# Two heads scored ahead of the loop inside FF2, class values computed in two parts, SyncE's order changed

### What is the reference?

```python
h = wavelet_tokens(x)                              # (8, 256, 256), B = 8 images
h = concat([cls_tok, h], axis=1)                   # S = 257 tokens, D = 256
def attn(h):                                       # L = 4 layers, H = 16 heads of 64
    for i in range(4):
        q, k, val = split(h @ W_qkv[i], 3)
        kr = r @ W_r[i]
        AC = einsum('bqhd,bkhd->bhqk', q + u, k)
        BD = einsum('bqhd,khd->bhqk', q + v, kr)
        prob = softmax((AC + BD) / 8)
        vec = einsum('bhqk,bkhd->bqhd', prob, val)
        h = layer_norm(h + vec @ W_o[i], ln1_g[i], ln1_b[i])
        ff = relu(h @ W_ff1[i] + b_ff1[i]) @ W_ff2[i] + b_ff2[i]
        h = layer_norm(ff, ln2_g[i], ln2_b[i])
    return h
h = h + attn(layernorm(h))
h = h + experts(layernorm(h))                      # 8 experts in 4 groups, one group chosen
```

### What was edited?

The next image's first two heads are scored, minimised and exponentiated before its iteration begins: the first head's scores stand in FF2 behind two chunks of its second group, the second head's in front of FF2's last chunks; VectorE takes their minima around the class queries, and ScalarE their exponentials in front of FF2's squares. The head loop then works two heads ahead with scores, minima and exponentials, transposes the head of its own number, and the order behind it is another: the last sums are inverted within the loop, and the key transposes stand in front of the second value product (in the last layer of the first too). Class values come in two parts, those of images 0 to 6 in a layer's first iteration and that of image 7 in its second. SyncE stores them in each of the two, in front of the query and key stacks, and loads the class block behind the first stack. GpSimd's second norm has one schedule in all iterations. The second square's sum is moved behind both copies of FF2's output.

```diff
--- before.py
+++ after.py
@@ -1478,6 +1478,12 @@
         chunk_at = lambda s: s // 2 + NP * (s % 2)
+        FIRST_IMAGES = slice(0, B - 1)
+        LAST_IMAGE = slice(B - 1, B)
+        class_images = lambda l, b: slice(0, B) if l == 0 else (FIRST_IMAGES, LAST_IMAGE)[b]
+        class_count = lambda l, b: 2 if l == 0 else 4 * l + 2 * b
+        class_due = lambda l, b: l > 0 and b < 2
+        AHEAD = 2
...
@@ -1513,11 +1519,13 @@
-            def store_vcls(atl):
-                hold(vcls_lo, atl(2, 2))
+            def store_vcls(l, b):
+                hold(vcls_lo, class_count(l, b))
+                images = class_images(l, b)
                 for copy, t in enumerate((0, 0, 1)):
-                    sp.dma_start(vbd_diagonal(io["vbd"], copy), vcl[:, t, :].rearrange("b (h d) -> b h d", h=H)).then_inc(vbd_out, 16)
+                    sp.dma_start(vbd_diagonal(io["vbd"], copy)[images],
+                                 vcl[0:images.stop - images.start, t, :].rearrange("b (h d) -> b h d", h=H)).then_inc(vbd_out, 16)
...
@@ -1607,15 +1615,19 @@
                     load_w("w_r_in", C_R, C_1, l + 1)
+                if class_due(l, b):
+                    store_vcls(l, b)
                 if kind.next and not kind.closing:
                     stack(at1, 0)
+                if kind.entry:
+                    load_vbd(at.g)
                 if kind.ln2 and not kind.routes:
...
                     stack(at1, 0)
-                if kind.entry:
-                    store_vcls(At(sp, l))
-                    load_vbd(at.g)
+                first_chunks = 4 if kind.entry else 0
+                for c in range(first_chunks):
+                    store_chunk(c)
                 if kind.next:
...
@@ -1623,11 +1635,11 @@
                         load_w("w_qk_in", c, c + 2 * HD, l + 1)
-                late = max(len(plan) - 3, 0)
-                for c in range(late):
-                    store_chunk(c)
+                late = max(len(plan) - (6 if kind.entry else 3), 0)
+                for c in range(first_chunks, late):
                     if c == 0 and kind.routes:
                         load_route_rows(b - 1)
+                    store_chunk(c)
                 if kind is FINAL:
...
@@ -1863,12 +1869,13 @@
-            def class_v():
+            def class_v(l, b):
+                images = class_images(l, b)
                 for half in range(2):
...
                     for i, (k, (a, m)) in enumerate((k, t) for k in range(KC) for t in TERMS):
-                        r_ = mm(bank[6 + half][0:B, :], hcls[:, m, k, :], w_part(W, a, c0 + k * 3 * HD, c0 + k * 3 * HD + 512),
+                        r_ = mm(bank[6 + half][0:images.stop - images.start, :], hcls[:, m, k, images], w_part(W, a, c0 + k * 3 * HD, c0 + k * 3 * HD + 512),
                                start=i == 0, stop=i == 5)
...
@@ -1884,6 +1891,16 @@
                 mm(bank[bk][:, 0:S], mean_w[:, :], t1[:, :], start=True, stop=True).then_inc(done, 1)
+            def scores(at, h):
+                if h in (0, NP):
+                    pe.wait_ge(stack_in[h // NP], at(192, 192))
+                for qt in range(QT):
+                    if h:
+                        pe.wait_ge(s_ok, at(32, 2 * h + qt - 1))
+                    q = qs[:, h, qt * P:(qt + 1) * P]
+                    mm(bank[qt][:, 0:S], q, kh[:, h, :], start=True, stop=False)
+                    mm(bank[qt][:, 0:S], q, kl[:, h, :], start=False, stop=True).then_inc(s_done, 1)
...
@@ -1915,6 +1932,20 @@
                 project_v(first, u)
+            pe.wait_ge(v_lo, 4)
+            for h in range(AHEAD):
+                scores(first, h)
+            def values_free(at, atl, l, b, kind):
+                pe.wait_ge(pc_lo, at(1, 1))
+                if kind.routes and b >= 2:
+                    pe.wait_ge(r.slot_ok, b - 1)
+                if kind.ln2:
+                    pe.wait_ge(vy_ok, at(1, 0))
+                if kind.closing:
+                    pe.wait_ge(cc_ok, atl(1, 1))
+                if class_due(l, b):
+                    pe.wait_ge(vcls_lo, class_count(l, b))
...
@@ -1930,14 +1961,8 @@
                 for h in range(H):
-                    if h in (0, NP):
-                        pe.wait_ge(stack_in[h // NP], at(192, 192))
-                    for qt in range(QT):
-                        if h:
-                            pe.wait_ge(s_ok, at(32, 2 * h + qt - 1))
-                        q = qs[:, h, qt * P:(qt + 1) * P]
-                        mm(bank[qt][:, 0:S], q, kh[:, h, :], start=True, stop=False)
-                        mm(bank[qt][:, 0:S], q, kl[:, h, :], start=False, stop=True).then_inc(s_done, 1)
+                    if h + AHEAD < H:
+                        scores(at, h + AHEAD)
                     if h == 0 and kind.ln2:
...
@@ -1954,10 +1979,15 @@
                         variance(sum2_ok, at(1, 0), 7, var2_done)
-                    if h == 2 and kind.routes and b >= 2:
+                    if h == 1 and kind.routes and b >= 2:
                         pe.wait_ge(r.xt_lo, b - 1)
-                    if h:
-                        transposes(at, h - 1)
+                    if h < H - 1:
+                        transposes(at, h)
+                    if h == H - 2:
+                        if not kind.routes:
+                            values_free(at, atl, l, b, kind)
+                            pv(at, 0)
+                        transposes(at, H - 1)
                     if kind.routes and b >= 2 and h == 4:
...
@@ -1975,31 +2005,25 @@
                         position_term(atl)
-                    if h == NP + 1 and kind.entry:
-                        pe.wait_ge(hcls_ok, atl(8, 0))
+                    if h == 5 and class_due(l, b):
+                        pe.wait_ge(hcls_ok, 8 * l - 1 + b)
+                        pe.wait_ge(vy_ok, at(1, 0))
                         pe.wait_ge(pc_lo, at(1, 1))
-                        class_v()
-                pe.wait_ge(pc_lo, at(1, 1))
-                if kind.routes and b >= 2:
-                    pe.wait_ge(r.slot_ok, b - 1)
-                if kind.ln2:
-                    pe.wait_ge(vy_ok, at(1, 0))
-                if kind.closing:
-                    pe.wait_ge(cc_ok, atl(1, 1))
-                if kind.entry:
-                    pe.wait_ge(vcls_lo, atl(2, 2))
-                pv(at, 0)
-                transposes(at, H - 1)
-                pe.wait_ge(s_ok, at(32, 32))
-                pv(at, 1)
+                        class_v(l, b)
+                if kind.next:
+                    pe.wait_ge(q_ok, at1(8, 8))
                 pe.wait_ge(ecol_ok, at(8, 8))
...
                     r_.then_inc(key_done, 1)
+                if kind.routes:
+                    values_free(at, atl, l, b, kind)
+                    pv(at, 0)
+                pe.wait_ge(s_ok, at(32, 32))
+                pv(at, 1)
...
@@ -2071,7 +2095,12 @@
                 for m_, cs in ((0, range(FC - 2)), (1, range(FC - 2)), (0, range(FC - 2, FC)), (1, range(FC - 2, FC))):
+                    if kind.next and m_ == 0 and cs.stop == FC:
+                        scores(at1, 1)
                     for c in cs:
+                        if kind.next and m_ == 1 and c == 2:
+                            pe.wait_ge(v_lo, at1(4, 4))
+                            scores(at1, 0)
                         if m_ == 0:
...
@@ -2148,6 +2178,21 @@
                 act.activation(pt[:, h, 0, :, 0:IMG], bank[2 + h % 2][:, :].rearrange("p (k s) -> p k s", k=QT), ACT.Copy).then_inc(p_hi, 1)
+            def exponentials(at, h):
+                for qt in range(QT):
+                    act.wait_ge(s_ok, at(32, 2 * h + qt + 1))
+                    act.activation(E[:, h % EB, qt, :], E[:, h % EB, qt, :], ACT.Exp, bias=nb[:, 2 * h + qt:2 * h + qt + 1],
+                                   scale=-1.0, accum_out=sums[:, qt, h:h + 1]).then_inc(e_ok, 1)
+            def class_column(at, h):
+                act.wait_ge(e_ok, at(32, 2 * h + 2))
+                both = E[:, (h - 1) % EB:(h - 1) % EB + 2, :, CLS].rearrange("p b k -> p k b").unsqueeze(2).broadcast_to([P, QT, 3, 2])
+                first, i = class_row(h - h % 4, 0), (h - 1) % 4
+                act.activation(ecol[:, :, first:first + 12].rearrange("p k (c i) -> p k c i", i=4)[:, :, :, i:i + 2], both, ACT.Copy).then_inc(ecol_ok, 1)
+            for h in range(AHEAD):
+                exponentials(first, h)
...
@@ -2163,35 +2208,30 @@
                 for h in range(H):
-                    for qt in range(QT):
-                        act.wait_ge(s_ok, at(32, 2 * h + qt + 1))
-                        act.activation(E[:, h % EB, qt, :], E[:, h % EB, qt, :], ACT.Exp, bias=nb[:, 2 * h + qt:2 * h + qt + 1],
-                                       scale=-1.0, accum_out=sums[:, qt, h:h + 1]).then_inc(e_ok, 1)
+                    if h + AHEAD < H:
+                        exponentials(at, h + AHEAD)
                     for s in slots(h, kind):
...
```

(110 more changed lines are left out.)

### Where does the old version spend its time?

One profiled execution on the slowest core, in us unless ns is written; L12 is line 12 of the kernel. 1 busy time (PEld: TensorE's weight loads), 2 busy tenths in 40 slices (PEclk: granted clock), 3 DMA queues, 4 the chain that ended last, 5 costly groups with the idle time before them and its releaser, 6 DMA issues.

```text
span 2491.4 us, 61244 instructions
## 1 busy us (share of the span) xinstructions
PE 2223.1 (89%) x19318; PEld 1660.7 (67%) x19318; DVE 1833.0 (74%) x5685; ACT 1607.2 (65%) x4899; POOL 1175.8 (47%) x2201
## 2 busy tenths in 40 slices
PE   0289999999989999999989999999899999988998
PEld 0257777777767777777667777777677777765655
DVE  8667777777767787777767777777678888886533
ACT  3257777776667777776667777777677777774322
POOL 1046555554556555555555555554566555541101
PEclk9889999999999999999999999999999999999999
DMA  3564444445554444444644444445543334345110
GB/s 118 140 172 116 106 107 112 113 129 155 132 158 123 111 109 111 106 123 144 180 118 114 113 110 113 121 135 146 158 106 97 94 100 109 99 136 187 54 46 23
DMA packets 378059, 295.35 MB, mean 119 GB/s; under 512 B 45087, under 2 KB 350721, under 8 KB 376739
## 3 DMA queue, kind: packets, MB, share of 16 engines
q1 hardware_dynamic: 370603, 272.41, 41.8%
q10 hardware_dynamic: 4864, 12.68, 1.5%
q0 software_dynamic: 2272, 6.35, 0.7%
HBM read 137.45 MB, written 72.07 MB: 84 GB/s over the span
## 4 chain that ended last, share of the span: by engine, by line
PE 33%; ACT 24%; DVE 12%; POOL 8%; SPq 7%; issue 6%; DMA 4%; DVEq 0%; POOLq 0%; ACTq 0%
ACT e_rows L2168 11%; PE bk L2066 5%; PE bk L2078 5%; SPq L1532 4%; PE bk L1272 4%; ACT p_flat L2150 4%; PE bk L2035 4%; PE bk L1906 3%; DVE x L2425 3%; DVE o_rows L2333 3%; ACT rel L2099 2%; POOL arena L1727 2%; PE bk L1894 2%; POOL arena L1725 2%; PE bk L1845 2%
## 5 line engine op out<-in xcount | busy, mean ns | idle before, releaser
L2168 ACT ACTIVATE e_rows<-e_rows,nb 128x257 f32<-128x257 f32 x1024 | 516.1, 515 | 34.9 <-DVE nb L2362 34.2
L2362 DVE CUSTOM_DVE_ANT_0 e_rows<-bk,arena 128x257 f32<-128x257 f32 x1024 | 390.1, 418 | 72.0 <-PE bk L1940 70.7
L1845 PE MATMUL bk<-hin,arena 128*128 128x257 f16 x3072 | 422.0, 274 | 16.7 <-DMA hin<-hd_dram 11.1
L2324 DVE TENSOR_TENSOR p_flat<-bk,p_flat 128x512 f16<-128x512 f32 x512 | 353.8, 691 | 66.7 <-ACT p_flat L2150 54.2
L1894 PE MATMUL bk<-ident,e_rows 128*128 128x128 f32 x2048 | 324.9, 281 | 51.8 <-ACT e_rows L2168 29.3
L1727 POOL TENSOR_TENSOR arena<-rel,arena 128x257 f16<-128x257 f32 x496 | 328.3, 662 | 41.4
L1845 PEld LDWEIGHTS bk<-hin,arena 128*128 128x128 f16 x3072 | 296.4, 97 | 67.4 <-issue 18.6
L1725 POOL TENSOR_SCALAR arena<-rel 128x257 f16<-128x257 f32 x496 | 203.7, 411 | 265.1 <-ACT rel L2099 258.4
L2150 ACT ACTIVATE p_flat<-bk 128x512 f16<-128x512 f32 x512 | 310.0, 605 | 7.9 <-PE bk L1894 7.9
L1894 PEld LDWEIGHTS bk<-ident,e_rows 128*128 128x128 f32 x2048 | 222.4, 141 | 136.9 <-ACT e_rows L2168 115.3
L1775 POOL TENSOR_SCALAR wf<-wf 128x256 f32<-128x256 f32 x216 | 94.1, 436 | 363.9 <-DMA wf<-in_w_dram 187.7
(11 more groups left out here) (327 smaller groups left out, 4232.8 us busy)
## 6 DMA issues: line engine op xcount, KB each, us to landing
arena<-arena SPq DMA_DIRECT2D x768, 128.5 KB, 3.5
wf<-in_w_dram SPq DMA_DIRECT2D x168, 128.0 KB, 2.8
w_split_dram<-wh SPq DMA_DIRECT2D x168, 128.0 KB, 2.4
xs_dram<-in_c_blank_dram SPq DMA_DIRECT2D x24, 772.5 KB
wf<-in_we_dram SPq DMA_DIRECT2D x96, 128.0 KB, 2.6
we_split_dram<-wh SPq DMA_DIRECT2D x96, 128.0 KB, 1.9
w_rest<-w_split_dram SPq DMA_DIRECT2D x12, 1024.0 KB, 17.2
arena<-we_split_dram SPq DMA_DIRECT2D x8, 1536.0 KB, 12.0
```

What stands on the lines that cost most here:

```text
L1845: r_ = mm(bank[4 + s % 2][:, 0:S], wcol(a, C_QKV, k, 3 * HD, chunk_at(s)), hin[:, m, k, :], start=i == 0, stop=i == 5)
L2168: act.activation(E[:, h % EB, qt, :], E[:, h % EB, qt, :], ACT.Exp, bias=nb[:, 2 * h + qt:2 * h + qt + 1], scale=-1.0, accum_out=sums[:, q ...
L2324: v.tensor_tensor(pt[:, h, 1, :, 0:IMG], bank[2 + h % 2][:, :].rearrange("p (k s) -> p k s", k=QT), pt[:, h, 0, :, 0:IMG], ALU.subtract).t ...
L2362: v.tensor_tensor_reduce(E[:, h % EB, qt, :], bank[qt][:, 0:S], cb[:, h, :], -SCORE, 3e38, ALU.add, ALU.min, nb[:, 2 * h + qt:2 * h + qt + ...
```

### How long did it take before?

| | before |
|---|---|
| median of three runs | 2495.08 us (2494.74 to 2496.54) |
| profiled execution, its own time | 2493.25 us |
| its span | 2491.4 us |
| granted TensorE clock, mean | 0.986 |
| PE busy | 2223.1 us (89%) |
| DVE busy | 1833.0 us (74%) |
| ACT busy | 1607.2 us (65%) |
| POOL busy | 1175.8 us (47%) |
| L2168, 1024 exponentials | 516.1 us, 515 ns each |
| L2362, 1024 minima | 390.1 us, 418 ns each |
| L1871, class values, 36 matmuls from 400 to 2000 us | 8.3 us, 379 ns each |

### Did it help?

The kernel now needs 0.86% more time.

| | before | after |
|---|---|---|
| median of four runs each | 2494.91 us (2492.88 to 2496.54) | 2517.22 us (2514.59 to 2519.16) |
| ratio to before | | 1.0086, 95% interval 1.0072 to 1.0100 |
| profiled execution, its own time | 2493.25 us | 2518.39 us |
| its span | 2491.4 us | 2516.3 us |

The change makes the kernel 22 us slower; the forecast was 2446 us. From the page after: the engines' busy times, then the transposes (busy and mean ns, then the idle time in front and what ended it), and under them the transposes on the page before.

What follows compares the result with a forecast made beforehand. The prediction took ScalarE to bound the middle images' head loop. From 2495 us it took 36 for two heads ahead and 22 at the entries, and added 9 of cost: 2446 us, 8 in 10 between 2410 and 2482.

Steps and rivals of the forecast that it cites:

- What bounds the loop: Middle image's head loop: ScalarE is the bound, 27.14 of 29.20 us busy, with 2.84 us of waiting in front of it.
- four exponentials would leave the saturated stretch: Head loop: four of 32 exponentials, about 0.5 us each, move in front of it, so some 2 us leave ScalarE's saturated stretch.
- 1.3 us an image from moving two heads ahead: Net gain per image, for the 28 images that end without a layer change: 36 us.
- the order behind the loop letting that gain through: Behind the head loop: earlier key transposes and sums should let the 1.3 us an image reach the row-factor stage.
- 1 us of stall: Middle of FF2: TensorE stands about 1 us because scores need banks that VectorE frees only with the last value subtraction.
- a wait of the second head: Around FF2: the second head's minimum waits for the class queries; no separate size given.
- The entries: Three layer entries: class values in two parts arrive in time, 7.5 us each, 22 us won; extra matmuls and stores cost 9.
- The strongest way to the other side: FF2 stall on all 31 boundaries, loop giving nothing back: 31 us lost, 13 won, about 2513 us; slower had chance 0.09.
- The delayed class row: Part of the slower case: FF2's squares behind the moved exponentials delay the class row; no separate size given.

### Why was the prediction wrong?

**What bounds the loop.** The prediction said that ScalarE bounds the head loop and has room in front of it. That holds: between the value copies and the row factors of a middle image its idle time before was at the head (4.26 us) and at the end of the loop and behind it (1.25 us). That four exponentials would leave the saturated stretch holds as well.

**The step that failed: 1.3 us an image from moving two heads ahead, and the order behind the loop letting that gain through.** Measured: a middle image lost 0.87 us from FF1 to the first row factor (43.69 to 44.56). Two terms were wrong: the order behind the loop made the kernel slower, and the gain in front of it, 36 us in the forecast, was hardly there.

The tail, the order at the end of the head loop, is the main cause of the slower kernel. The change put the transposes of the last two heads in front of TensorE's last key projection, while VectorE kept that projection's take in front of its last two low parts and the key rows. TensorE waited 0.46 us for VectorE, VectorE 1.48 us for TensorE, and ScalarE, finished early, stood 2.45 us instead of 1.25. With only the last projection moved back in front of those transposes, the changed kernel took 2494.4 instead of 2517.2 us, and the stretch from FF1 to the first row factor 43.42. The prediction named this order as what carries the gain on, because the key transposes and the sums come sooner; it did not walk the three engines' orders through the last two heads. The Trainium skill, "PSUM — Partial Sum Buffer", section "Engine vs sequencer instructions", says that the queues of ScalarE, VectorE and GpSimd are strict FIFO and that matmuls start and complete in program order. The trace agrees: VectorE's low parts of heads 14 and 15 start at 1461.55 us, behind the take at 1461.21 us of a key projection that they don't need.

The head, the scoring inside FF2, was mis-sized. The forecast set about 2 us of moved exponentials against 1 us of stall and a wait of the second head, and put 1.3 us as the net; its own terms leave 1.0 us at most. (Its mean of 0.517 us for an exponential is 515 ns on the page before.) By the trace after it is 0.31 us on ScalarE, and putting the two heads back out of FF2 cost 0.30. With the last projection moved back, so that no ring hides it, the stage of class row and head loop was 1.41 us shorter than before (31.54 against 32.95) and FF2 1.15 us longer (6.56 against 5.41). The stall was 0.24 us in the changed kernel, not 1. What was left out is that the exponentials bring their scores along: 0.45 us a head of TensorE, which stand in front of FF2's last matmuls, so that the class row begins 12.03 us behind FF1's start instead of 10.74. ScalarE's idle time was mostly not filled but moved: it now waits 2.08 us for the first minima.

So the ring is 23 us of the 71 us between the forecast of 2446 us and the 2517 us measured. Without the ring (2494.4 us) two heads ahead still costs 11 us against the kernel with only the class values in two parts (2483.1 us), where the forecast had 36 us won. By the traces of these two the middle images win 3.2 us (1036.1 to 1032.9), while the entries lose 7.7 (211.1 to 218.8), the last layer's images b = 2 to 6 5.3 and the closing images 1.3.

**The entries.** The prediction had 22 us won and 9 lost for class values in two parts, 13 net. The sum is what that part measured alone (2483.1 against 2496.2 us, 13 us), but by luck, as its terms are not. The entries, each layer's first image, gave 16.8 us in it, and the class values did not arrive in time: the wait for the class block only shrank, from 4.95 to 2.17 us at layer 2. In the changed kernel the stores of layer 2 were out 15 us before the read (1244.64 and 1259.87 us), but SyncE had the first query and key stack, 12 DMAs that took it 13.88 us, between them, and the wait is

```profile
1264.92 0.27 PE L2044 MATMUL bk<-pkr,vbd 128*128 128x257 f16 x1 [4.47 <-DMA vbd<-vbd_dram]
...
1265.77 1.50 PE L1923 MATMUL bk<-p_flat,arena 128*64 128x257 f16 x12 [0.23 <-DVE x L2477]
```

In the kernel with only the class values in two parts, the read put in front of the stack ended the wait and brought the entries' row-factor stages to 7.0 to 7.2 us, and the time stayed where it was (2482.0 against 2483.1 us): the image behind each entry took longer, at layer 2 with a wait of 2.10 us for its hidden rows, whose read SyncE now issued later. So a wait removed at the entry was not a gain of the same size, as the forecast had assumed.

**The strongest way to the other side** was put at 2513 us, near the 2517 measured, but by another mechanism: a stall of 1 us in FF2 at every boundary. The delayed class row was in it, the ring at the end of the loop was not, so the nearness is luck.

**The last layer** lost 13.8 us in the five images b = 2 to 6, which the forecast did not have. With the last projection moved back they got back 5.9 of them; 2.6 came with the class values in two parts alone. VectorE carries routing work there, and its wait for the projection is 2.42 us in the fifth image instead of the middle image's 1.48. The changed kernel in this fifth image, TensorE and then the windows of 5 us (granted clock third from the right):

```profile
2065.92 0.63 PE L1911 MATMUL bk<-ident,e_rows 128*128 128x128 f32 x4 [1.29 <-DVE p_flat L2369]
2067.47 1.09 PE L1911 MATMUL bk<-ident,e_rows 128*128 128x128 f32 x4 [0.93 <-DVE p_flat L2369]
2068.36 1.50 PE L1851 MATMUL bk<-hin,arena 128*128 128x257 f16 x6
```

```profile
2060.00:2065.00 5.00, 4.25 (x39) 3.19 (x37) 4.74 (x20) 5.00 (x18) 3.98 (x8) 1.00 0.80 169
2065.00:2070.00 5.00, 3.15 (x16) 2.59 (x17) 2.53 (x15) 1.97 (x6) 2.07 (x4) 0.73 0.31 73
```

TensorE stood 1.29 us, worked 0.63 and stood 0.93. The granted clock is 1.00 from 2065 to 2067 us and 0.50 from 2067.5 to 2070, so it fell around the second wait: the last projection takes 1.50 us instead of 0.83. With the last projection moved back the stage from class row to row factors of this image took 33.5 us instead of 35.7. The Trainium skill, "TensorE: Matmul & The Clock Gate", Part 1, has two rates of the array, 1.2 and 2.4 GHz, and a clock gate that sets them. The trace agrees: the projection's longer time lies where the granted clock is 0.50, the lower level, and the mean of 0.73 is of a stretch that has both.

**What stays open.** In two images of the last layer (b = 4 and 6) the changed kernel's row-factor stage also took 9.9 and 8.5 us instead of 7.0. ScalarE's first copy there began 1.4 us or more behind the matmul that it waits for, and TensorE stood 2.11 and 2.18 us; in b = 4 the granted clock was then 0.51 from 2077.5 to 2080.5 us, and twelve value matmuls took 1.50 us instead of 0.86. Nothing in the trace says why the copy was late. With the last projection moved back and the class block read in front of the stack, the changed kernel took 2487.9 us, 6 us more than the kernel that has the class values and that read without two heads ahead, with intervals that overlap; which of its waits in the closing images and the last layer does that was not tried apart. Nor were the smaller parts of the change, such as the second square's sum, the last sums inside the loop and the place of the key transposes.

### What carries over to other kernels?

When a loop is made to run further ahead, walk its last two turns on every engine: what the loop no longer does there changes who stands in front of whom, and one instruction that an engine does too late can keep three engines waiting for each other (here 23 us of 2517 hung on the place of six matmuls an image). Work moved into another engine's idle time brings its producers along; count what they push back before counting the idle time as won. And a result computed earlier is worth little until the queue that carries it has it early too, and what is moved up in that queue pushes back what stands behind it: here the hidden rows of the next image.

### What did the runs show of the hardware?

- TensorE waited 1.29 us, worked 0.63 and waited 0.93, and the granted clock went from 1.00 to 0.50 around the second wait, so the ring cost more there than its waits: 2.2 us of TensorE standing and then 0.67 us more on the last projection's six matmuls.
- With the stores of 14 KB to DRAM issued 15 us ahead of their read, TensorE still waited 4.47 us for the read at layer 2 (4.95 before). In the kernel with only the class values in two parts it waited 2.17 us there, and not at all once the read stood in front of the 12 DMAs of the stack.
